# A tokenizer, attention and mixture-of-experts block: expert table, zero rows and down weights prepared in the last steps of attention

## The edit

The table of tiles, the zero rows and their writes to `xs_d`, and the load of the down weights move from the head of the expert stage to the tail of the attention stage. Their tiles lie in memory that attention has done with: the two image buffers `xk` and the buffer of probabilities. The identity matrix and `low_half` are kept from attention and not loaded again. The low parts of the down weights are computed on DVE (before: POOL), and the load and the split of the up weights come behind the load of the first tile and behind its first operations. On POOL, the last pair of images has its gates and slots worked out after 2 of the 8 scatters of the pair before it (before: after all 8); the other 6 go behind them.

```diff
+        self.table = part(0, 4 * NT + NT + TH + 2 * EXPERTS)
+        self.zeros = part(1, 4 * ROW)
...
 def stage_attention(...)
+            sp.wait_ge(s["tok_done"], B)
+            sp.dma_start(plan.table, tables_d).then_inc(s["table_in"], 16)
             for i in range(B + 1, B + AGES - 1):
                 step([Image(0, i - a, B) for a in range(AGES)])
+            sp.wait_ge(s["attended"], 3 * B)
+            sp.dma_start(down_view(probs_all), down_k.rearrange("e p c -> p e c")).then_inc(s["down_in"], 16)
+            sp.wait_ge(s["ends_ready"], 1)
+            for e in range(EXPERTS):
+                end = sp.value_load(plan.end_i[0:1, e:e + 1], ...)
+                sp.dma_start(xs_d[ds(end, TILE), :].rearrange("(p a) e -> p (a e)", a=4), plan.zeros).then_inc(s["filled"], 16)
+            sp.wait_ge(s["down_in"], 16)
+            sp.wait_ge(s["filled"], 16 * EXPERTS)
...
-                if at[9].live and at[9].par == 1:
+                if at[9].live and at[9].par == 1 and not is_image(at[9], B - 3) and not is_image(at[9], B - 1):
                     send(at[9], range(2, SUBS))
...
-                if at[8].live and at[8].par == 1:
+                if is_image(at[8], B - 3):
+                    send(at[8], range(0, 1))
+                elif is_image(at[8], B - 1):
+                    send(Image(0, B - 3, B), range(1, SUBS))
+                    send(at[8], range(0, SUBS))
+                elif at[8].live and at[8].par == 1:
                     send(at[8], range(0, 2))
...
             run_steps(dve, B, step)
+            nc.vector.memset(plan.zeros, 0.0)
+            dve.wait_ge(s["table_in"], 16)
+            dve.wait_ge(s["route_chain"], CHAIN * (B // 2))
+            nc.vector.tensor_copy(plan.end_i, run[:, 0]).then_inc(s["ends_ready"], 1)
+            link(1, tt(plan.used, run[:, 0], plan.bases, ALU.subtract))
...
+            link(n + 13, nc.vector.tensor_copy(plan.owner_i, plan.owner))
...
 def stage_experts(...)
         def _(sp):
-            sp.dma_start(table[:, :], tables).then_inc(s["load"], 16)
-            sp.dma_start(ident[:, :], ident_d).then_inc(s["load"], 16)
-            sp.dma_start(wd[:], down_k.rearrange("e p c -> p e c")).then_inc(s["down_load"], 16)
-            sp.dma_start(wu_f[:], up_w.rearrange("(m p) e -> p m e", p=P)).then_inc(s["up_load"], 16)
-            sp.wait_ge(s["consts"], 1)
-            sp.wait_ge(s["ends_ready"], 1)
-            for e in range(EXPERTS):
...
-            sp.wait_ge(s["filled"], 16 * EXPERTS)
...
                 if at[2].live:
                     load(at[2])
+                if at[2].first:
+                    sp.dma_start(wu_f[:], up_w.rearrange("(m p) e -> p m e", p=P)).then_inc(s["up_load"], 16)
...
         def _(pool):
-                nc.gpsimd.tensor_tensor(all_l[:, e:e + 4, :], wd[:, e:e + 4, 0:WD], all_h[:, e:e + 4, :].bitcast(F32),
-                                        ALU.subtract).then_inc(s["down_low"], 1)
...
         def _(act):
             for e in range(0, EXPERTS, 4):
                 nc.scalar.copy(all_h[:, e:e + 4, :], wd[:, e:e + 4, 0:WD]).then_inc(s["down_high"], 1)
-            act.wait_ge(s["up_load"], 16)
-            nc.scalar.copy(wu_h[:], wu_f[:]).then_inc(s["up_split"], 1)
-            act.wait_ge(s["tables_ready"], 1)
+            act.wait_ge(s["down_high"], 2)
...
                 if at[1].live:
                     high_x(at[1])
                     high_down(at[1])
+                if at[1].first:
+                    act.wait_ge(s["up_load"], 16)
+                    nc.scalar.copy(wu_h[:], wu_f[:]).then_inc(s["up_split"], 1)
...
         def _(dve):
+            for e in range(0, EXPERTS, 4):
+                dve.wait_ge(s["down_high"], e // 4 + 1)
+                tt(all_l[:, e:e + 4, :], wd[:, e:e + 4, 0:WD], all_h[:, e:e + 4, :].bitcast(F32), ALU.subtract
+                   ).then_inc(s["down_low"], 1)
...
                 if at[1].live:
                     low_x(at[1])
                     pick(at[1])
+                if at[1].first:
+                    dve.wait_ge(s["up_split"], 1)
+                    tt(wu_l[:], wu_f[:], wu_h[:].bitcast(F32), ALU.subtract).then_inc(s["up_split"], 1)
                 if at[0].live:
                     low_hidden(at[0])
```

More of the change, by code:

```diff
@@ L76, in __init__, with is_image, down_view @@
         self.live = not isinstance(self.n, int) or 0 <= self.n < B
+def is_image(im, n):
+    return isinstance(im.n, int) and im.n == n
+def down_view(space):
+    return space[:, 0:EXPERTS * (2 * DFF + 2)].rearrange("p (e c) -> p e c", e=EXPERTS)
 AGES = 10
@@ L103, in tile_count, with __init__, part @@
     return -(-((2 * B * N + EXPERTS * (TILE - 1)) // TILE) // 4) * 4
+class TilePlan:
+    def __init__(self, xk, B):
+        NT, TH = tile_count(B), -(-B * N // TILE)
+        free = [(x[:].rearrange("p t g -> p (t g)"), [0]) for x in xk]
+        def part(b, *shape):
+            flat, start = free[b]
+            piece = flat[:, start[0]:start[0] + math.prod(shape)]
+            start[0] += math.prod(shape)
+            return piece if len(shape) == 1 else piece.rearrange("p (a b) -> p a b", a=shape[0])
+        self.table = part(0, 4 * NT + NT + TH + 2 * EXPERTS)
+        self.hot, self.past, self.past_end = [part(0, NT, EXPERTS) for _ in range(3)]
+        self.over = part(0, EXPERTS, TH)
+        self.place_i, self.owner_i = part(0, NT).bitcast(I32), part(0, NT).bitcast(I32)
+        self.zeros = part(1, 4 * ROW)
+        self.mine = part(1, NT, EXPERTS)
+        self.owner, self.begun, self.live, self.offset, self.place, self.place_f = [part(1, NT) for _ in range(6)]
+        self.used, self.full, self.ends = [part(1, EXPERTS) for _ in range(3)]
+        self.end_i = part(1, EXPERTS).bitcast(I32)
+        self.spare = self.table[:, 0:4 * NT].rearrange("p (t a) -> p t a", a=4)
+        self.tiles = self.table[:, 4 * NT:5 * NT]
+        self.steps = self.table[:, 5 * NT:5 * NT + TH]
+        self.experts = self.table[:, 5 * NT + TH:5 * NT + TH + EXPERTS]
+        self.bases = self.table[:, 5 * NT + TH + EXPERTS:]
 def stage_attention(nc, B, x_k, txt, w_center, w_halo, tok_b, tok_g, tok_beta, wqk, wv, wproj,
-                    w1, b1, w2, b2, beta, tri_d, rank_d, token_d, ident_d, aug_d, h1_d, x2_d, xs_d, run):
+                    w1, b1, w2, b2, beta, tri_d, rank_d, token_d, ident_d, tables_d, down_k, aug_d, h1_d, x2_d, xs_d, run,
+                    ident, low_half, xk, probs_all, plan):
     with ExitStack() as ctx:
@@ L116, in sem @@
             return ctx.enter_context(nc.semaphore(name))
-        ident = sb("ident", [P, P])
-        low_half = sb("low_half", [P, 1])
         neg_half = sb("neg_half", [P, 2])
@@ L132, in stage_attention @@
         query_row = sb("query_row", [1, PAIRS, N])
-        xk = [sb(f"xk{b}", [P, KC + KH, NP]) for b in range(2)]
         h = [sb(f"tok{b}", [TOK, 2, E]) for b in range(8)]
@@ L140, in stage_attention @@
         k_aug = [sb(f"k_aug{b}", [P, PAIRS, N], F32R) for b in range(4)]
-        probs_all = sb("probs", [P, 2 * PAIRS * 2 * N])
         probs = probs_all[0:TOK].rearrange("p (t q e n) -> p t q e n", t=2, q=PAIRS, e=2)
@@ L208, in stage_attention @@
             stats3 rstd3 moved x2_once x2_ready x2_turned x2h_ready x2l_ready w1_done u_ready logits_done lg_ready
-            route_in route_exp route_chain chosen_ready largest_ready pick_chain counts_done counts_ready slotted beta_added""".split()
+            route_in route_exp route_chain chosen_ready largest_ready pick_chain counts_done counts_ready slotted beta_added
+            table_in table_chain ends_ready down_in filled""".split()
         s = {n: sem(n) for n in names}
@@ L357, in _ @@
                 step([Image(0, i - a, B) for a in range(AGES)])
+            sp.wait_ge(s["tok_done"], B)
+            sp.dma_start(plan.table, tables_d).then_inc(s["table_in"], 16)
             for i in range(B + 1, B + AGES - 1):
                 step([Image(0, i - a, B) for a in range(AGES)])
+            sp.wait_ge(s["attended"], 3 * B)
+            sp.dma_start(down_view(probs_all), down_k.rearrange("e p c -> p e c")).then_inc(s["down_in"], 16)
+            sp.wait_ge(s["ends_ready"], 1)
+            for e in range(EXPERTS):
+                end = sp.value_load(plan.end_i[0:1, e:e + 1], min_val=e * region_rows(B), max_val=(e + 1) * region_rows(B) - TILE)
+                sp.dma_start(xs_d[ds(end, TILE), :].rearrange("(p a) e -> p (a e)", a=4), plan.zeros).then_inc(s["filled"], 16)
+            sp.wait_ge(s["down_in"], 16)
+            sp.wait_ge(s["filled"], 16 * EXPERTS)
             sp.wait_ge(h1_out, 32 * B)
@@ L1151, in _, with link, by_tile, by_expert @@
             run_steps(dve, B, step)
+            def link(n, ins):
+                ins.then_inc(s["table_chain"], 1)
+                dve.wait_ge(s["table_chain"], n)
+            NT, TH = tile_count(B), -(-B * N // TILE)
+            def by_tile(a):
+                return a.unsqueeze(2).broadcast_to([P, NT, EXPERTS])
```

(93 more changed lines are left out.)

## The program it belongs to

```python
logits = _gelu(x @ w1 + b1) @ w2 + b2
routing = jax.nn.softmax(logits, axis=-1)
topv, topi = jax.lax.top_k(routing, TOP_K)            # 2 of 8 experts
sparse = jnp.sum(jax.nn.one_hot(topi, E, dtype=routing.dtype) * topv[..., None], axis=-2)
sparse = sparse / (jnp.sum(sparse, axis=-1, keepdims=True) + EPS)
z = _gelu(jnp.einsum('bsh,ehd->bsed', x, down_w) + down_b)
expert_out = jnp.einsum('bsed,edh->bseh', z, up_w)
moe_out = jnp.einsum('bseh,bse->bsh', expert_out, sparse)
return _layer_norm(x + moe_out, gamma, beta)
```

## The kernel as it stood

| what | value |
|---|---|
| time, median of 3 runs (lowest to highest) | 2490.52 us (2485.54 to 2491.5) |
| the profiled execution: its own time, its span | 2476.74 us, 2474.7 us |
| busy: PE, PEld, DVE, ACT, POOL | 1932.8, 1609.9, 1679.7, 1052.6, 1151.5 us |
| stretch 1840 to 1870 us: PE, DVE, POOL busy | 0.00, 0.12, 19.82 us |
| stretch 1870 to 1900 us: PE, DVE, POOL busy | 0.32, 13.87, 8.29 us |
| granted TensorE clock, 1860 to 1900, 1900 to 1930, 1930 to 1960 us | 0.50, 0.84, 1.00 |
| PE busy, 1930 to 1960 us | 30.00 us |
| tile load `xg<-xs_d`, issue to landing | 3.7 us |

### One profiled run, no edit

The page is one execution under the profiler, slowest core; times in us unless marked ns, Lnnn a source line. Parts: engine busy times, 40 slices in busy tenths (PEclk is TensorE's granted clock), DMA queues, the critical chain, the costliest instruction groups (busy, mean ns, idle before and its releaser), DMA issues. The chain is left out here.

```text
span 2474.7 us, 51930 instructions
## 1 busy us (share of the span) xinstructions
PE 1932.8 (78%) x16288; PEld 1609.9 (65%) x16289; DVE 1679.7 (68%) x4511; ACT 1052.6 (43%) x1724; POOL 1151.5 (47%) x2043
## 2 busy tenths in 40 slices
PE   2788988989898888889888898898842999998000
PEld 2667777777677677767767776776522999997000
DVE  2567777767676677767667776777523888886686
ACT  0134444444344344434434443444422766765223
POOL 1011444434444444434434443444462777777576
PEclk9899999999999999999999999999655999999555
DMA  4445555555455555545555454554215444443886
GB/s 142 130 121 144 144 151 157 139 146 154 127 151 145 140 140 149 147 132 136 157 138 143 134 157 129 146 155 118 74 46 189 163 167 156 168 160 130 330 319 262
DMA packets 190563, 379.49 MB, mean 153 GB/s; under 512 B 44256, under 2 KB 138080, under 8 KB 179680
## 3 DMA queue, kind: packets, MB, share of 16 engines
q1 hardware_dynamic: 153440, 319.19, 44.0%
q0 software_dynamic: 36864, 57.15, 7.4%
HBM read 235.36 MB, written 139.82 MB: 152 GB/s over the span
## 5 line engine op out<-in xcount | busy, mean ns | idle before, releaser
L647 PE MATMUL ps_tok<-w_tok,xk 128*98 128x192 f32 x3072 | 594.0, 338 | 77.5 <-DMA k_aug<-key_rows 44.6
L988 DVE TENSOR_REDUCE maxes<-ps_m 114x4 f32<-114x912 f32 x384 | 422.4, 1100 | 311.5 <-PE ps_m L698 307.8
L647 PEld LDWEIGHTS ps_tok<-w_tok,xk 128*98 128x98 f32 x3072 | 485.6, 169 | 123.8 <-issue 81.2
L547 ACT ACTIVATE probs<-ps_e 114x912 f32<-114x912 f32 x384 | 356.2, 928 | 366.7 <-PE ps_e L722 330.5
L471 POOL DMA_INDIRECT xs_d<-x2p,slot x256 | 293.6, 1147 | 72.3 <-issue 72.3
L1293 POOL DMA_INDIRECT o_d<-o_g,dest x256 | 258.2, 1008 | 88.1 <-issue 87.0
L698 PE MATMUL ps_m<-k_aug,q_aug 49*114 49x228 f32 x1536 | 154.1, 279 | 74.6 <-DMA k_aug<-aug_d 74.3
L400 POOL TENSOR_TENSOR var_eps<-mv,eps 114x2 f32<-114x2 f32 x64 | 12.5, 195 | 404.8 <-DVE mv L1029 404.8
L742 PE MATMUL ps_oy<-probs,v 114*32 114x228 f32 x3072 | 199.7, 380 | 1.2 <-DVE o_n L1007 0.6
L722 PE MATMUL ps_e<-q_aug,k_aug 50*114 50x228 f32 x1536 | 185.2, 320 | 17.4 <-issue 15.7
L722 PEld LDWEIGHTS ps_e<-q_aug,k_aug 50*114 50x114 f32 x1536 | 109.1, 179 | 102.0 <-issue 78.5
(11 more groups left out here) (244 smaller groups left out, 4992.1 us busy)
## 6 DMA issues: line engine op xcount, KB each, us to landing
xk<-in_x_k SPq DMA_DIRECT2D x64, 1176.0 KB, 5.2
aug_d<-qk_c SPq DMA_DIRECT2D x256, 171.0 KB, 3.2
xg<-xs_d SPq DMA_DIRECT2D x64, 544.0 KB, 3.7
q_aug<-aug_d SPq DMA_DIRECT2D x128, 171.0 KB, 4.1
k_aug<-aug_d SPq DMA_DIRECT2D x128, 171.0 KB, 4.1
parts<-o_d SPq DMA_DIRECT2D x19, 1152.0 KB, 6.9
q_aug<-aug_d SPq DMA_DIRECT2D x128, 85.5 KB, 3.1
k_aug<-aug_d SPq DMA_DIRECT2D x128, 85.5 KB, 3.9
```

Of the source, the lines that this page charges most:

```text
L547: nc.scalar.activation(probs[:, t, pp:pp + 2].rearrange("p a e n -> p e a n"), pair_scores(ps_e), ACT.Exp, scale=SCALE).then_inc(s["exp_do ...
L647: mm = pe.matmul(ps_tok[0:PT, t * E:(t + 1) * E], xk[b][:, k, t * PT:(t + 1) * PT], w_tok[:, k, :], start=(k == 0), stop=(k == KC + KH - 1))
L988: nc.vector.tensor_reduce(maxes[im.par][:, t, :, pp:pp + 2], pair_scores(ps_m), AX.X, ALU.max).then_inc(s["max_read"], 1)
```

## Forecast, written ahead of the run

POOL was taken to bound attention's tail, then DVE the expert head: 24.6 us won, 4.0 given back leaves 20.6, 2 us go to TensorE's clock, so about 18.5 us reach the end: 2472 us, range 2464 to 2482.

## On the chip

| | before | after |
|---|---|---|
| median, 4 runs each (lowest to highest) | 2491.01 us (2485.54 to 2493.84) | 2457.33 us (2452.69 to 2461.17) |
| profiled execution: its own time, its span | 2476.74 us, 2474.7 us | 2461.17 us, 2459.2 us |

What follows compares the result with a forecast made beforehand.

Steps and rivals of the forecast that it cites:

- the main mechanism: Expert stage's head: zero writes, table and wait for down weights fall away behind the opening at 1868; 24.6 us won.
- the level that the gain was taken from: Time of the kernel before, taken as 2490.5 us, from which 18.5 us of gain were subtracted.
- the width of the range: Whole kernel: 2464 to 2482 us around the predicted 2472 us.
- the gain in the head: Expert stage's head: first fx_l at 1878.2 instead of 1902.76, 24.6 us won; up split gives back 4.0, leaving 20.6.
- the tail of attention: End of attention: POOL's scatters bound it, zero writes land under the last ones, and the expert stage still opens about 1868.
- the forecast's own counter-case: Attention's tail: zero writes and weight load crowd the scatters, ending attention some 15 us later; with slower first tiles 2489 us.
- 2 us for TensorE's lower clock: Between the first two tiles' fx_l: TensorE waits and keeps 1.2 GHz for longer, costing 2 us.
- POOL's order: Attention's tail: six scatters behind the last gates make region ends known 8.5 us earlier, near 1844; zero writes issued by 1862.

## Looking back

### Why the prediction was wrong in size, and what of it held

The forecast was 2472 us with a range of 2464 to 2482, from 2490.5 us less 18.5; measured were 2457.33 us. The direction was right, and so was the main mechanism; that attention's tail would stay as long as it was, was not.

**The main cause of the faster time is work taken out of the head of the expert stage, where TensorE stood idle.** From the opening of that stage to its first up product the kernel took 45.31 us and takes 20.58. In the old head the first tile's load waited until the zero writes had landed, 27.79 us behind the opening. The preparation moved into attention's tail, where the transfer engines were only 0.17 to 0.25 busy (in stretches of 10 us from 1840 to 1870 us of the trace of before). In what follows, the seam is the time from the last event of attention that both kernels share to the first up product: 81.49 us before, 62.19 and 61.02 us in two traces of the change. The zero writes carry the largest part: with them alone put back at the head the seam is 70.12 us, and the kernel's ratio to before is 0.9951 [0.9921, 0.9981]. The down weights carry the next part: with their load alone put back the seam is 67.37 us, the ratio 0.995 [0.9926, 0.9974]. With the head's order alone changed, and nothing moved into attention, the seam shrinks by 3.0 us only (ratio 0.9978 [0.9951, 1.0004]). The table was not put back alone; in the trace of before it was done at 1879.52 us, 16.45 us ahead of the first tile's load, so it was not what that load waited for.

**Step that failed: the level that the gain was taken from, and the width of the range.** The forecast took the median of three runs, 2490.5 us, as the level of the kernel before, though its own profiled execution took 2476.74, and let the lower end of the range lie 8 us under the forecast, where the three runs and the profiled one already spread over 14.8 us. On one chip, 33 runs of the kernel before lay from 2471.59 to 2497.64 us, median 2485.29, and ten of the changed one from 2453.02 to 2477.21, median 2465.56: 19.7 us apart, ratio 0.9923 [0.9898, 0.9948]. The forecast missed by 14.7 us. Of these, 5.2 are the level (2490.52 against 2485.29), 8.2 are the four recorded runs of the changed kernel, which lay that far below the median of its ten later ones, and 1.2 are the gain itself (19.7 against 18.5). The median of the ten lies inside the forecast's range. Why the recorded runs fell so is open: the two ratios' intervals overlap between 0.9898 and 0.9915, and no run repeats the 33.7 us. No trace shows anything faster outside the seam: with only the four tiles placed elsewhere the ratio was 0.9996, and from the first up product to the end the kernels take 561.2 us before and 562.5 and 559.8 us after.

**Term of the seam's sum that was too small: the gain in the head, forecast at 20.6 us.** The forecast counted from the opening to the second tile's fx_l, the low part of its input; counted so, the gain was 23.9 and 24.1 us, and to the first up product 24.7 and 25.0. The forecast sized the two subtractions now on VectorE, the low parts of the down and of the up weights, by the 6.09 us that the one for the up weights (below: the split) had taken. That row was taken beside POOL's own subtraction, which ended at 1889.89 us (1881.60 + 8.29), 3.22 us ahead of the split's end; alone the same split takes 3.36 us. So VectorE did next to nothing in the 2.87 us that they overlapped, and its rate was nearly twice what the row seemed to say. The low parts of the down weights took 4.49 us in both parts where 8.1 were reckoned. The first fx_l came 7.8 us behind the opening instead of 10.0, now set by the tile's load and its transposes, and from the first fx_l to the second it was 7.71 us instead of 8.8. The Trainium skill, GPSIMD Engine Reference, section Specifications, lists GpSimd's SBUF interfaces as shared with VectorE, with contention for VectorE instructions that have two SBUF inputs; the split is one, and the trace agrees, 6.09 us against 3.36.

**Term that was taken as nothing: the tail of attention, 4.5 and 5.4 us.** The forecast let the zero writes land under the last scatters for free. They held the scatters up: with 250 to 310 GB/s moving, the stage opened 9.26 and 8.34 us behind POOL's last scatter, 4.07 us before. With the zero writes alone out of the tail that gap is 4.04 us again. The writes were held up too: with no scatters beside them they moved at 399 GB/s. This was the forecast's own counter-case, with 15 us as its price. The Trainium skill, DMA: Bandwidth & Descriptors, section Queues, rings and completion order, says that each transfer engine alternates between the queues that have work. The traces bear out that scatters and writes slow each other; no run here shows how one engine divides its turns.

**Term that no trace shows: 2 us for TensorE's lower clock.** The forecast had TensorE wait between the first two tiles and so stay longer at 1.2 GHz. In both kernels the granted clock rises to 2.4 GHz during the first tile's last down products, ahead of the first up product, whose matmuls run at 0.25 to 0.35 us either way. From the second fx_l to the first up product it took 5.89 us before and 5.05 and 5.01 us after, so nothing was lost there.

**That the seam came out near the forecast is in part luck.** To the first up product the head gained 24.7 and 25.0 us where 18.6 were forecast (20.6 less the 2 of the clock), and the tail lost 5.4 and 4.5 us where nothing was: two errors of opposite sign, which leave 19.3 and 20.5 us of seam in two traces, where 18.5 were forecast.

**POOL's order** was right but is small: with the last gates behind all eight scatters again, the opening came 1.5 and 2.4 us later, with a zero write as the last to land, and the time was not told from the change's (2461.68 against 2465.56 us).

### What to carry to other kernels

Ask of every stage's head what in it depends on the stage before only through data that is known early. Here 25 us of TensorE's idle time went, and 5 came back because bulk writes shared the transfer engines with the scatters that close the stage. Before sizing an operation by a row, look at what ran beside it on the engine's neighbour. And before subtracting a gain of 0.8% from a median of three, look at how far single runs lie apart. An event that both kernels share gives the seam within about 1 us in one trace (62.19 and 61.02 us in two), where ten runs leave 6 us of interval on either side.

### What the runs showed of the hardware

- A VectorE subtraction with two SBUF inputs of 128x3072 elements takes 3.36 us alone and 6.09 and 6.08 us where a GpSimd subtraction, also with two SBUF inputs, runs in its first 2.9 us: VectorE all but stands still meanwhile. The GpSimd subtraction is not slowed: its two parts take 4.15 and 4.18 us, though VectorE's runs beside the second alone.
- The same subtraction over 128x4096 elements, in two instructions, takes 4.49 us on VectorE and 8.29 us on GpSimd.
- Eight writes of 544 KB to DRAM with nothing beside them move at 399 GB/s; beside the scatters of GpSimd the two together move at 251 to 310 GB/s, and the next stage opens 8.3 and 9.3 us behind the last scatter instead of 4.0 to 4.1.
- Single runs of an unchanged kernel spread over 1.05% (2471.59 to 2497.64 us) on one chip, and the time goes roughly with the mean granted clock of the run: 2493 and 2496 us at 0.905, 2477 to 2489 us at 0.909, 2472 and 2474 us at 0.913, though at 0.906 it ranges from 2480 to 2498 us. Whether the clock makes the time or longer waits lower it was not tried. In the traces the shared event lies anywhere from 1828.4 to 1842.6 us, with nearly the same work ahead of it.
